# Expert tiles in two sets: thirteen that are certainly full begin while the last twelve batches are still being sorted

## The chip, the cores and the metric

The kernel runs on one core of a Trainium2 chip. The metric is the time on the device of one execution, in microseconds (us), as the median of several runs; beside it there is one profiled execution, from which all rows come. Engines are called PE (TensorE), DVE (VectorE), ACT (ScalarE), POOL (GpSimd) and SP (SyncE, which only starts transfers here).

## What is computed

32 batches of 128 tokens with 128 features pass a gated cross attention and then a gated layer of 8 experts, of which each token uses one:

```python
x = x + tanh(g_xattn) * xattn(ctx, ctx, layernorm(x), mask, W_merge, b_merge)   # per batch
def ffn(hidden):                                  # hidden = layernorm(x), 4096 tokens
    probs = softmax(hidden @ Wr)                  # 8 experts
    e, p_max = argmax(probs), max(probs)
    outs[e] = gelu(hidden @ W1[e] + b1[e], exact) @ W2[e] + b2[e]    # 128 -> 512 -> 128
    return p_max * outs[e]                        # that of the token's own expert
x = x + tanh(g_ffn) * ffn(layernorm(x))
```

All products are in float32.

## The kernel before

**Batch phase.** The batches go through in 8 groups `g` of G = 4. An order written out by hand (`for i in range(NG + 3)` on PE, `range(NG + 2)` on ACT and DVE) runs the stages of three groups beside each other: in step `i` scores of group `i`, mixing and merging of group `i-1`, routing of group `i-2`. For each group DVE finds the expert of each token (`largest` L644 up to `one_hot` L665), PE counts tokens before each token and before each group in one bank that sums over all groups (`ranks` L947, `counts` L961, both into `k_ps`), DVE turns that into a row number (`select_rank` L687, `place` L697), and POOL scatters the group's rows into a table in device memory, one indirect transfer for each batch (`scatter`, L389). The table has one region of 4096 + 128 rows for each expert, so a token's row number is known as soon as its own group is ranked. A row holds the 128 features, mean, variance, reciprocal deviation, gate, token number and shift.

**Table of tiles.** After group 7, DVE (L779 to L803) reads the 8 counts from the bank and works out for each of the 39 tiles (32 + 7, the most there can be) its expert `e_i`, its first row `st_i` and the row limit `skip`; a tile is 128 rows of one expert. Tiles of an expert that isn't full are moved back so that they end at its last row, and tokens that were done before are not written again. The wide steps work on 42 x 7 = 294 elements, the others on 7, 8 or 42. `then(...)` makes the next DVE instruction wait for the one inside.

**Tile phase.** SP reads the start into a register (`start_of` L301) and loads the tile `hx` (`load` L308), once all 32 scatters have landed (L314). ACT normalizes it (L528), PE transposes it (`turn` L1014), ACT copies it out (L535), PE multiplies by W1 (`up` L1024, four products), ACT applies gelu (L544), PE multiplies by W2 (`down` L1035). DVE copies gate and token number (`stage` L821), adds the bias to the residual (L823), copies the expert's two weight matrices to fixed places (`stage_weights` L833, L837), and adds up the result (`finish` L846, L848), which POOL scatters to the output (L422). PE's order for step `s` is `turn(s)`, `up(s-1)`, `down(s-2)`; DVE's is `stage(s)`, `stage_weights(s)`, `finish(s-4)`. W1's places are three (UN), those of W2 and `hx` six (STEP), those of the output three. Every six tiles DVE reads six expert numbers from memory into registers (`load_experts` L808), each with a check of its bounds:

```python
_, values = nc.values_load_multi_w_load_instructions(
    e_i[0:1, bass.ds(row, 1), 0:STEP]..., engines=(DVE,), min_val=0, max_val=E - 1)
```

On PE, ACT, DVE and SP the first nine tiles are written out and the other 30 are five turns of a loop (`Fori`) over six tiles; on POOL a loop runs over all. Before tile 0, when the tables are ready, PE runs 16 products whose results nobody reads (`warm_up` L975), and DVE copies the weights of tiles 0 to 2 (L853 to L855).

Of the kernel before, what the change touches and what calls it, by code (L numbers as in the profile page):

```python
# [21 lines left out]
P = 128  # L22
B, S, D = 32, 128, 128
E, F = 8, 512
# [9 lines left out]
LOOPS = (TILES - UN - 4) // STEP  # L34

FIRST = TILES - STEP * LOOPS

ROWS = -(-TILES // STEP)
LEAD = ROWS * STEP - TILES
# [10 lines left out]

WARM_UP = 16
# [13 lines left out]
def build(nc, x, ctx_n, ctx_t, mask, gates_b, wm_wr, w_1, w_2, b_2, out):  # L65
    with ExitStack() as stack:
# [35 lines left out]
        t_f = sb("t_f", [P, ROWS * STEP])  # L102
# [43 lines left out]

        cnt = sb("cnt", [P, E])
# [3 lines left out]
        zero8 = sb("zero8", [P, E])  # L151
        ctile = sb("ctile", [P, E])
        dcnt = sb("dcnt", [P, E - 1])
        past = sb("past", [P, ROWS * STEP, E - 1])
        tmp_a = sb("tmp_a", [P, ROWS * STEP, E - 1])
        tmp_b = sb("tmp_b", [P, ROWS * STEP, E - 1])
        ef = sb("ef", [P, ROWS * STEP])
        prior = sb("prior", [P, ROWS * STEP])
        nsel = sb("nsel", [P, ROWS * STEP])
        nsel2 = sb("nsel2", [P, ROWS * STEP])  # L160
        k1 = sb("k1", [P, ROWS * STEP])
        k128 = sb("k128", [P, ROWS * STEP])
        stf = sb("stf", [P, ROWS * STEP])
        thr = sb("thr", [P, ROWS * STEP])
        skip = sb("skip", [P, ROWS * STEP])
        e_i = sb("e_i", [P, ROWS, EROW], I32)
        st_i = sb("st_i", [P, ROWS * STEP], I32)
# [9 lines left out]
        oidx = [sb(f"oidx{u}", [P, 1], I32) for u in range(UN)]  # L177
        ob = [sb(f"ob{u}", [P, D]) for u in range(UN)]
# [67 lines left out]
        row_out = sem("row_out")  # L246
        probe_out = sem("probe_out")
        tables = sem("tables")
# [11 lines left out]
        store_begun = sem("store_begun")  # L260
        tile_out = [sem(f"tile_out{u}") for u in range(UN)]
# [5 lines left out]
        def tile(s, i):  # L267
            return s if i is None else i * STEP + s

        def lap(s, i, slots):  # L270

            return s // slots if i is None else i * (STEP // slots) + s // slots
# [4 lines left out]
        def _(sp):  # L277
# [22 lines left out]
            def start_of(s, i=None):  # L300
                return sp.value_load(st_i[0:1, bass.ds(tile(s + LEAD, i), 1)], min_val=0, max_val=E * REGION - P)  # L301

            def load(s, i, start):
                if s >= STEP:

                    sp.wait_ge(staged, tile(s, i) - (STEP - 1))
                    sp.wait_ge(normed_t, tile(s, i) - (STEP - 1))
# [12 lines left out]

        @block.gpsimd
        def _(pool):
# [28 lines left out]
            count_up(t_f[:, :], [[1, ROWS * STEP]], -LEAD, 0)  # L351
# [28 lines left out]
            def scatter(g):  # L380

                pool.wait_ge(slot_up, g + 1)
                pool.wait_ge(gate_up, g + 1)
                if g == 0:

                    pool.wait_ge(consts, 1)
                for j in range(G):
                    b = G * g + j
                    nc.gpsimd.indirect_dma_start(  # L389
                        out=table, out_offset=bass.IndirectOffsetOnAxis(ap=slot[:, b:b + 1].bitcast(U32), axis=0),  # L390
                        in_=rows[:, b, :], in_offset=None,
                        bounds_check=table_end, oob_is_err=True).then_inc(row_out, 16)
# [43 lines left out]
            for u in range(UN):  # L436
                pool.wait_ge(tile_out[u], 16 * (TILES // UN))

        @block.scalar
        def _(sc):  # L440
# [81 lines left out]
            def norm_tile(s, i=None):  # L522

                sc.wait_ge(tile_in[s % STEP], lap(s, i, STEP) * 16 + 16)
                if s >= UN:
                    sc.wait_ge(t_turned, tile(s, i) - (UN - 1))
# [4 lines left out]
            def turn_copy(s, i=None):  # L531
                sc.wait_ge(t_turned, tile(s, i) + 1)
                if s >= UN:
                    sc.wait_ge(up_done, tile(s, i) - (UN - 1))
                nc.scalar.copy(htt[s % UN][:, :], ht_ps[s % 2][:, 0:P]).then_inc(t_up, 1)  # L535

            def gelu(s, i=None):
                u = s % UN
                sc.wait_ge(up_done, tile(s, i) + 1)
                if s >= UN:  # L540
                    sc.wait_ge(dn_done, tile(s, i) - (UN - 1))
# [7 lines left out]
            for s in range(FIRST - 1):  # L549
                norm_tile(s + 1)  # L550
                turn_copy(s)
                if s >= 1:
                    gelu(s - 1)
            with sc.Fori(0, LOOPS) as i:
                for s in range(FIRST - 1, FIRST - 1 + STEP):
                    norm_tile(s + 1, i)
                    turn_copy(s, i)
                    gelu(s - 1, i)
            turn_copy(TILES - 1)
            gelu(TILES - 2)  # L560
            gelu(TILES - 1)

        @block.vector
        def _(dve):
# [143 lines left out]

            stats_q(0)
# [24 lines left out]
            for i in range(NG + 2):  # L734
# [6 lines left out]
                if i == 0:  # L741
# [4 lines left out]
                    last.then_inc(bias_up, 1)  # L746
                if 2 <= i:
# [6 lines left out]
                    one_hot(i - 2)  # L754
                if 1 <= i < NG + 1:
# [19 lines left out]
                if 2 <= i:  # L775
                    gate(i - 2)


            dve.wait_ge(counted, NG)  # L779
            then(nc.vector.tensor_tensor(cnt[:, :], k_ps[:, 0:E], base_f[:, :], ALU.subtract))  # L780
            nc.vector.tensor_tensor(dcnt[:, :], cnt[:, 1:E], cnt[:, 0:E - 1], ALU.subtract)
            then(nc.vector.tensor_scalar(cnt_i[:, :], cnt[:, :], float(P - 1), None, ALU.add))
            then(nc.vector.tensor_scalar(nt_i[:, :], cnt_i[:, :], P.bit_length() - 1, None, ALU.arith_shift_right))
            then(nc.vector.tensor_copy(nt[:, :], nt_i[:, :]))
            then(nc.vector.tensor_tensor_scan(ctile[:, :], nt[:, :], zero8[:, :], 0.0, ALU.add, ALU.add))

            wide = [P, ROWS * STEP, E - 1]
            then(nc.vector.tensor_tensor(past[:, :, :], t_f[:, :].unsqueeze(2).broadcast_to(wide),
                                         ctile[:, 0:E - 1].unsqueeze(1).broadcast_to(wide), ALU.is_ge))
            nc.vector.tensor_reduce(ef[:, :], past[:, :, :], AX, ALU.add)  # L790
            nc.vector.tensor_tensor(tmp_a[:, :, :], past[:, :, :], nt[:, 0:E - 1].unsqueeze(1).broadcast_to(wide), ALU.mult)
            then(nc.vector.tensor_tensor(tmp_b[:, :, :], past[:, :, :], dcnt[:, :].unsqueeze(1).broadcast_to(wide), ALU.mult))
            nc.vector.tensor_copy(e_i[:, :, 0:STEP], ef[:, :].rearrange("p (r t) -> p r t", r=ROWS))
            nc.vector.tensor_reduce(prior[:, :], tmp_a[:, :, :], AX, ALU.add)
            then(nc.vector.tensor_reduce(nsel[:, :], tmp_b[:, :, :], AX, ALU.add))

            nc.vector.tensor_scalar(nsel2[:, :], nsel[:, :], cnt[:, 0:1], None, ALU.add)
            then(nc.vector.tensor_tensor(k1[:, :], t_f[:, :], prior[:, :], ALU.subtract))
            then(nc.vector.tensor_scalar(k128[:, :], k1[:, :], 1.0, float(P), ALU.add, ALU.mult))
            nc.vector.tensor_tensor(stf[:, :], k128[:, :], nsel2[:, :], ALU.min)  # L800
            then(nc.vector.tensor_tensor(thr[:, :], k128[:, :], nsel2[:, :], ALU.subtract))
            nc.vector.scalar_tensor_tensor(st_i[:, :], ef[:, :], float(REGION), stf[:, :], ALU.mult, ALU.add)
            nc.vector.tensor_scalar(skip[:, :], thr[:, :], p_f[:, 0:1], SKIP, ALU.is_gt, ALU.mult).then_inc(tables, 1)  # L803


            experts = []

            def load_experts(row):  # L808
                _, values = nc.values_load_multi_w_load_instructions(
                    e_i[0:1, bass.ds(row, 1), 0:STEP].rearrange("p r t -> p (r t)"), engines=(mybir.EngineType.DVE,),  # L810
                    min_val=0, max_val=E - 1)
                experts[:] = values

            def stage(s, i=None):
                v = s % STEP
                e = experts[(s + LEAD) % STEP]
                dve.wait_ge(tile_in[v], lap(s, i, STEP) * 16 + 16)
# [264 lines left out]
```

## Time and profile before

| | |
|---|---|
| median of 3 runs (lowest to highest) | 167.68 us (167.49 to 168.21) |
| the profiled execution | 167.39 us, of which its span from the first to the last instruction 165.6 us |
| busy: PE, PE weight loads | 133.0 us (80%), 120.6 us (73%) |
| busy: DVE, ACT, POOL | 112.2 us (68%), 111.5 us (67%), 94.9 us (57%) |
| mean granted clock of PE | 0.951 of full speed |
| chain that ended last, by engine | PE 58%, issue 8%, DVE 8%, DMA 8%, POOL 5%, ACT 5% |

Busy shares are means over both phases; a busy PE is not PE at its peak, since products are pipelined. The granted clock is 1.00 at 2.4 GHz and 0.50 at 1.2 GHz. "Issue" in the chain is time in which an engine waited for nothing that the profile shows, such as for register instructions, which are not recorded as busy.

### The profile page before, as it was taken

The page shows a single profiled execution, that of the slowest core. Times are in us where ns is not written, and L with a number is a line of the kernel's source. Part 1 is how long each engine was busy: PE and PEld are TensorE (multiplying, and loading weights), DVE is VectorE, ACT ScalarE, POOL GpSimd, SP SyncE. Part 2 cuts the span into 40 slices and gives each one's busy share as a digit, 9 for nine tenths or more (in the row PEclk, how much of TensorE's full clock was granted, in tenths as well). Part 3 has the DMA queues.
Part 4 walks back from the last instruction along what each step waited for, and adds up shares of the span by engine and source line. Part 5 has one row for each costly group of instructions (what it writes and reads, how often), then busy time and mean ns, then how long its engine had stood idle before and what let it go on. Part 6 is the DMA issues. An engine that isn't in the chain of part 4 may idle for free.

```text
span 165.6 us, 4530 instructions
## 1 busy us (share of the span) xinstructions
PE 133.0 (80%) x1082; PEld 120.6 (73%) x1082; DVE 112.2 (68%) x524; ACT 111.5 (67%) x382; POOL 94.9 (57%) x128
## 2 busy tenths in 40 slices
PE   0487699898898894139699999999999999999500
PEld 0255488797897873013599999999999999999400
DVE  1668956987897988855377489299397595895200
ACT  3745558989988643200698898888888888987200
POOL 8788883177667677772006628547357277276510
PEclk9999999999999999656999999999999999999975
DMA  4899999961111111211323313213123132011000
GB/s 128 244 381 422 419 448 425 386 174 54 39 66 33 54 50 52 68 50 35 81 60 87 88 40 93 67 50 93 41 71 92 40 81 76 16 32 50 9 0 0
DMA packets 11998, 19.44 MB, mean 117 GB/s; under 512 B 2225, under 2 KB 8884, under 8 KB 11344
## 3 DMA queue, kind: packets, MB, share of 16 engines
q1 hardware_dynamic: 9680, 14.92, 26.4%
q0 software_dynamic: 2304, 4.37, 8.0%
q8 instruction: 5, 0.08, 0.2%
q14 instruction: 9, 0.07, 0.2%
HBM read 14.36 MB, written 5.37 MB: 119 GB/s over the span
## 4 chain that ended last, share of the span: by engine, by line
PE 58%; issue 8%; DVE 8%; DMA 8%; POOL 5%; ACT 5%; SPq 3%; POOLq 0%; ACTq 0%; DVEq 0%
PE bank L1035 21%; PE bank L1024 21%; PE bank L924 6%; DMA xs<-in_x 5%; POOL table L389 4%; PE bank L909 3%; PE bank L1014 3%; DVE st L628 3%; ACT ms L471 2%; SPq L282 2%; PE bank L898 2%; DMA table<-rows,slot 1%; DMA hx<-table 1%; PE bank L882 1%; POOL out L422 1%
## 5 line engine op out<-in xcount | busy, mean ns | idle before, releaser
L422 POOL DMA_INDIRECT out<-ob,oidx x39 | 41.1, 1053 | 41.0 <-DVE ob L848 29.9
L544 ACT ACTIVATE act<-bank,w1s 128x128 f32<-128x128 f32 x156 | 44.5, 369 | 9.5 <-PE bank L1024 8.2
L1035 PE MATMUL bank<-w2s,act 128*128 128x128 f32 x312 | 41.4, 276 | 0.6 <-ACT act L544 0.6
L389 POOL DMA_INDIRECT table<-rows,slot x32 | 31.7, 990 | 17.6 <-issue 14.3
L1024 PE MATMUL bank<-htt,w1s 128*128 128x128 f32 x312 | 41.2, 275 | 0.0
L1035 PEld LDWEIGHTS bank<-w2s,act 128*128 128x128 f32 x312 | 38.0, 192 | 0.9 <-ACT act L544 0.9
L1024 PEld LDWEIGHTS bank<-htt,w1s 128*128 128x128 f32 x312 | 37.9, 192 | 0.0
L528 ACT ACTIVATE hln<-hx 128x128 f32<-128x128 f32 x39 | 19.8, 507 | 12.2 <-DMA hx<-table 12.1
L833 DVE COPY w1s<-w 128x516 f32 x39 | 18.1, 463 | 5.8 <-issue 3.0
L821 DVE COPY gp<-hx 128x2 f32<-128x2 f32 x39 | 6.3, 162 | 17.0 <-issue 15.3
L837 DVE COPY w2s<-w 128x512 f32 x39 | 16.2, 416 | 0.0
L447 ACT ACTIVATE qn<-xs,nmr,r 128x128 f32<-128x128 f32 x32 | 13.6, 483 | 2.4 <-DVE nmr L591 2.4
L848 DVE SCALAR_TENSOR_TENSOR ob<-bank,gp,xz 128x128 f32<-128x128 f32 x39 | 13.3, 341 | 2.7 <-PE bank L1035 2.6
L823 DVE SCALAR_TENSOR_TENSOR xz<-b,hx 128x128 f32<-128x128 f32 x39 | 13.4, 343 | 0.0
L462 ACT ACTIVATE prob<-bank,nmax 128x128 f32<-128x128 f32 x32 | 11.3, 366 | 1.3 <-DVE nmax L598 1.2
L924 PEld LDWEIGHTS bank<-ms,cn 128*128 128x128 f32 x64 | 8.6, 208 | 4.6 <-issue 4.6
L1014 PE MATMUL bank<-ident,hln 128*128 128x128 f32 x39 | 10.7, 275 | 1.4 <-ACT hln L528 1.4
L924 PE MATMUL bank<-ms,cn 128*128 128x128 f32 x64 | 9.9, 302 | 2.3 <-ACT ms L471 2.1
L898 PE MATMUL bank<-ct,qt 128*128 128x128 f32 x64 | 10.5, 317 | 1.2 <-ACT qt L454 1.1
L578 DVE BATCH_NORM_STATS2 st<-xs 128x6 f32<-128x128 f32 x32 | 6.9, 277 | 6.3 <-DMA xs<-in_x 6.2
L898 PEld LDWEIGHTS bank<-ct,qt 128*128 128x128 f32 x64 | 9.4, 225 | 2.4 <-issue 1.4
L909 PE MATMUL bank<-wms,prob 128*128 128x128 f32 x64 | 9.6, 297 | 1.8 <-DVE wms L613 1.8
(116 smaller groups left out, 206.1 us busy)
## 6 DMA issues: line engine op xcount, KB each, us to landing
hx<-table SPq DMA_DIRECT2D x39, 67.0 KB, 1.8
w<-in_w SPq DMA_DIRECT2D x1, 2064.0 KB, 17.7
w<-in_w SPq DMA_DIRECT2D x1, 2048.0 KB, 21.9
xs<-in_x SPq DMA_DIRECT2D x1, 1024.0 KB, 8.1
ct<-in_ctx_t SPq DMA_DIRECT2D x1, 1024.0 KB, 11.4
cn<-in_ctx_n SPq DMA_DIRECT2D x1, 1024.0 KB, 13.4
out<-ob,oidx POOLq DMA_INDIRECT x39, 2.3
table<-zrow SPq DMA_DIRECT2D x1, 536.0 KB, 25.2
```

The costliest lines, as they stand in the source:

```text
L389: nc.gpsimd.indirect_dma_start(out=table, out_offset=bass.IndirectOffsetOnAxis(ap=slot[:, b:b + 1].bitcast(U32), axis=0), in_=rows[:, b, : ...
L422: nc.gpsimd.indirect_dma_start(out=out, out_offset=bass.IndirectOffsetOnAxis(ap=oidx[u][:, 0:1].bitcast(U32), axis=0), in_=ob[u][:, :], in ...
L528: nc.scalar.activation(hln[s % UN][:, :], h[:, 0:D], ACT.Identity, bias=h[:, C_SHIFT:C_SHIFT + 1], scale=h[:, C_RSTD:C_RSTD + 1]).then_inc ...
L544: last = nc.scalar.activation(act[u][:, cs], up_ps[u][:, cs], ACT.Gelu, bias=w1s[u][:, F + c:F + c + 1])
L833: nc.vector.tensor_copy(w1s[s % UN][:, :], w1[:, bass.ds(e, 1), :].rearrange("p o f -> p (o f)")).then_inc(w1_staged, 1)
L837: nc.vector.tensor_copy(w2s[v][:, :], w2[:, bass.ds(e, 1), :].rearrange("p o f -> p (o f)")).then_inc(w2_staged, 1)
L898: last = nc.tensor.matmul(s_ps[g % 2][:, js], qt[:, g % 2, js], ct[:, G * g + j, :], start=False, stop=(j == G - 1), skip_group_check=True)
L909: last = nc.tensor.matmul(m_ps[:, js], prob[:, g % 2, js], wms[:, g % 2, js], start=True, stop=True)
L924: last = nc.tensor.matmul(y_ps[:, js], cn[:, G * g + j, :], ms[:, g % 2, js], start=False, stop=(j == G - 1), skip_group_check=True)
L1014: nc.tensor.transpose(ht_ps[s % 2][:, 0:P], hln[s % UN][:, :], ident[:, :]).then_inc(t_turned, 1)
L1024: last = nc.tensor.matmul(up_ps[u][:, cs], w1s[u][:, cs], htt[u][:, :], start=True, stop=True)
L1035: last = nc.tensor.matmul(dn_ps[u][:, 0:D], act[u][:, cs], w2s[s % STEP][:, cs], start=(c == 0), stop=(c == FC - 1))
```

## The change

The 39 tiles become two sets. Of the first GA = 5 groups' 2560 tokens at least 2560 / 128 - 7 = 13 tiles are full, whatever the routing. These NA = 13 are set A: their experts and starts come from the counts after group 4 (`count_first`, `table_first_experts`, `table_first_starts`), they need only the first 20 scatters, and have no row limit. The other NB = 26 tiles, set B, hold what is left of each expert. Their table is worked out in five parts, which DVE runs between the first tiles. All loops are written out. PE's 16 products without use are gone, as are the weights of tiles 1 and 2 ahead of the loop; the load of expert numbers has no check of bounds any more. The output has six places (NO) in place of three.

```diff
-LOOPS = (TILES - UN - 4) // STEP
+GA = 5
+NA = GA * G - (E - 1)
+NB = TILES - NA
+NO = 6
...
-        ht_ps = [bank[1], bank[6]]
+        ht_ps = [bank[1], bank[0]]
-        dn_ps = [bank[5], bank[7], bank[0]]
+        dn_ps = [bank[7], bank[5], bank[6]]
...
# SP
-            sp.wait_ge(tables, 1)
+            sp.wait_ge(tables_a, 1)
             starts = [start_of(s) for s in range(UN)]
             sp.wait_ge(zero_out, 16)
-            sp.wait_ge(row_out, 16 * B)
-            for s in range(FIRST):
-                load(s, None, starts[s] if s < UN else start_of(s))
-            with sp.Fori(0, LOOPS) as i:
-                for s in range(FIRST, FIRST + STEP):
-                    load(s, i, start_of(s, i))
+            sp.wait_ge(row_out_a, 16 * GA * G)
+            for s in range(NA):
+                load(s, starts[s] if s < UN else start_of(s))
+            sp.wait_ge(tables_b, 1)
+            sp.wait_ge(row_out_b, 16 * (B - GA * G))
+            for s in range(NA, TILES):
+                load(s, start_of(s))
...
# POOL: one more count_up (t_end) at the start; stores written out
-            with pool.Fori(0, TILES // UN) as i:
-                for u in range(UN):
-                    pool.wait_ge(tile_done, i * UN + (u + 1))
-                    pool.sem_inc(store_begun, 1)
-                    store(i * UN + u, u)
+            for s in range(TILES):
+                pool.wait_ge(tile_done, s + 1)
+                store(s, s % NO)
...
# DVE
+            def count_first():
+                dve.wait_ge(counted, GA)
+                nc.vector.tensor_tensor(cnt_a, k_ps[:, 0:E], base_f, ALU.subtract).then_inc(counts_read, 1)
+            def table_first_experts():
+                dve.wait_ge(counts_read, 1)
+                then(nc.vector.tensor_copy(cnt_ai, cnt_a))
+                then(nc.vector.tensor_scalar(full_i, cnt_ai, P.bit_length() - 1, None, ALU.arith_shift_right))
+                then(nc.vector.tensor_copy(full, full_i))
+                nc.vector.tensor_scalar(step_a, full, -float(P), float(REGION), ALU.mult, ALU.add)
+                then(nc.vector.tensor_tensor_scan(upto_a, full, zero8, 0.0, ALU.add, ALU.add))
+                then(nc.vector.tensor_tensor(past_a, wide_of(t_f, RA * STEP), wide_by(upto_a, RA * STEP), ALU.is_ge))
+            def table_first_starts():
+                nc.vector.tensor_reduce(ef_a, past_a, AX, ALU.add)
+                then(nc.vector.tensor_tensor(tmp_s, past_a, wide_by(step_a, RA * STEP), ALU.mult))
+                nc.vector.tensor_copy(e_ai[:, :, 0:STEP], ef_a)
+                then(nc.vector.tensor_reduce(sum_a, tmp_s, AX, ALU.add))
+                nc.vector.tensor_tensor(st_ai, sum_a, t_end[:, 0:RA * STEP], ALU.add).then_inc(tables_a, 1)
+            def tiles_taken():        # 4 short operations on 8 elements, each in then()
+            def count_all():          # as count_first, for counted >= NG
+            def tiles_left():         # 6 short operations, 5 of them in then()
+            def table_experts():      # past in then(), ef, first_b in then(), e_i      (210 or 30 elements)
+            def table_windows():      # rows_b, tmp_b in then(), step_b in then(), tmp_a in then()
+            def table_limits():       # nsel, prior in then(), nsel2, k128 in then()
+            def table_starts():       # stf, thr in then(), st_i, skip -> tables_b
...
+                    table_row, engines=(mybir.EngineType.DVE,), min_val=0, max_val=E - 1,
+                    skip_runtime_bounds_check_because="experts are sums of seven comparisons")
...
             # step i of the batch phase, after row_max
+                if i == GA + 2:
+                    count_first()
             # after one_hot(i - 2)
+                if i == NG + 1:
+                    dve.wait_ge(w_in, 48)
+                    dve.wait_ge(tables_a, 1)
+                    load_experts(e_ai[0:1, 0, 0:STEP])
+                    stage_weights(0)
             # after gate(i - 2)
+                if i == GA + 2:
+                    table_first_experts()
+                if i == GA + 3:
+                    table_first_starts()
+                    tiles_taken()
-            (L779 to L803, the table; weights of tiles 0 to 2; the loops)
+            count_all()
+            stage(0)
+            for s in range(TILES + 4):
+                if 1 <= s < TILES:
+                    next_experts(s)          # load_experts at s = 6, 12, 13, 19, 25, 31, 37
+                    stage(s)
+                    stage_weights(s)
                 if s >= 4:
                     finish(s - 4)
+                if s == 1: tiles_left()
+                if s == 2: table_experts()
+                if s == 3: table_windows()
+                if s == 4: table_limits()
+                if s == 5: table_starts()
...
# PE
             def ranks(g):
+                if g == GA:
+                    pe.wait_ge(counts_read, 1)
...
             # step i, after scores(i)
+                if i == GA + 2:
+                    counts(i - 3)
-                if i >= 3:
+                if i >= 3 and i != GA + 2:
                     counts(i - 3)
...
-            pe.wait_ge(tables, 1)
-            warm_up()
+            pe.wait_ge(x1_up, NG)
+            pe.wait_ge(x1_t_up, NG)
+            pe.wait_ge(shifted, NG)
...
             def down(s):
+                if s == 2:
+                    pe.wait_ge(counts_read, 2)
```

Index brackets `[:, :]` are left out in the lines above, and the waits in the tile functions that differ only by a loop's counter. `finish` copies the token number in set A, in place of adding `skip` to it.

## Rows read from the trace of the kernel before

**Rows 1.** Chain that ended last, in order: start us, us, what.

```profile
20.50 2.05 PE bank L924 x8
...
74.99 2.40 DMA table<-rows,slot
77.61 0.36 SPq L308
78.16 1.92 DMA hx<-table
...
86.35 0.89 PE bank L1024 x8
...
152.59 0.89 PE bank L1024 x8
```

**Rows 2.** Timeline of PE: start us, us, instruction, idle before it and releaser.

```profile
56.67 0.22 PE L968 MATMUL bank<-hot,ones_b 128*128 128x24 bf16 x3
...
72.94 6.03 PE L975 MATMUL bank<-ones_b 128*128 128x512 bf16 x16 [5.88 <-DVE skip L803]
...
80.05 0.33 PE L1014 MATMUL bank<-ident,hln 128*128 128x128 f32 x1 [1.08 <-ACT hln L528]
...
91.87 1.06 PE L1024 MATMUL bank<-htt,w1s 128*128 128x128 f32 x8
```

**Rows 3.** Timeline of DVE, end of the batch phase and the table.

```profile
59.86 0.23 DVE L706 TENSOR_SCALAR rows<-lrec,tg 128x4 f32<-128x4 f32 x1
60.39 0.19 DVE L644 TENSOR_REDUCE lmax<-bank 128x4 f32<-128x32 f32 x1 [0.30 <-PE bank L943]
...
61.90 0.69 DVE L620 TENSOR_TENSOR rows<-bank,xs 128x512 f32<-128x512 f32 x1 [0.35 <-PE bank L924]
...
64.23 0.23 DVE L706 TENSOR_SCALAR rows<-lrec,tg 128x4 f32<-128x4 f32 x1
65.07 0.19 DVE L644 TENSOR_REDUCE lmax<-bank 128x4 f32<-128x32 f32 x1 [0.61 <-PE bank L943]
...
65.97 0.24 DVE L665 TENSOR_TENSOR hot<-cand,cmax 128x32 bf16<-128x32 f32 x1
66.56 0.19 DVE L687 TENSOR_TENSOR rsel<-bank,hot 128x32 f32<-128x32 f32 x1 [0.35 <-PE bank L957]
...
67.44 0.16 DVE L780 TENSOR_TENSOR cnt<-bank,base_f 128x8 f32<-128x8 f32 x1
...
68.68 0.47 DVE L788 TENSOR_TENSOR past<-t_f,ctile 128x294 f32<-128x294 f32 x1
...
72.64 0.24 DVE L803 TENSOR_SCALAR skip<-thr,p_f 128x42 f32<-128x42 f32 x1
```

**Rows 4.** Timeline of DVE, first instructions after expert loads, and of two later tiles.

```profile
75.85 0.43 DVE L833 COPY w1s<-w 128x516 f32 x1 [2.96 <-issue]
...
83.35 0.17 DVE L821 COPY gp<-hx 128x2 f32<-128x2 f32 x1 [2.20 <-issue]
...
107.53 0.17 DVE L821 COPY gp<-hx 128x2 f32<-128x2 f32 x1 [2.71 <-issue]
...
108.94 0.15 DVE L821 COPY gp<-hx 128x2 f32<-128x2 f32 x1
...
114.56 0.15 DVE L821 COPY gp<-hx 128x2 f32<-128x2 f32 x1
```

**Rows 5.** Timeline of POOL, the twentieth scatter.

```profile
59.57 0.97 POOL L389 DMA_INDIRECT table<-rows,slot  x1 [0.30 <-issue]
```

**Rows 6.** Timeline of SP, tile loads; the time runs over all issues of the row.

```profile
77.61 1.41 SPq L308 DMA_DIRECT2D hx<-table  x3
...
79.77 1.42 SPq L308 DMA_DIRECT2D hx<-table  x2
```

**Rows 7.** Stretches: length, busy us by engine (instructions), PE clock, DMA share, GB/s.

```profile
68.00:70.00 2.00, 0.00 (x0) 0.00 (x0) 1.86 (x7) 0.00 (x0) 1.39 (x3) 0.50 0.11 36
76.00:78.00 2.00, 2.00 (x7) 0.72 (x6) 1.96 (x6) 0.00 (x0) 0.00 (x0) 0.54 0.10 34
```

More of the change, by code:

```diff
@@ L259, in build, with row_of @@
         tile_done = sem("tile_done")
-        store_begun = sem("store_begun")
-        tile_out = [sem(f"tile_out{u}") for u in range(UN)]
+        tile_out = [sem(f"tile_out{u}") for u in range(NO)]
         def load_of(g):
             return next(i for i, (a, b) in enumerate(LOADS) if a <= g < b)
[L267 to L272, printed above, removed]
+        def row_of(s):
+            return (s // STEP, s % STEP) if s < NA else ((s - NA) // STEP, (s - NA) % STEP)
         block = stack.enter_context(nc.Block())
@@ L548, in _ @@
             norm_tile(0)
-            for s in range(FIRST - 1):
-                norm_tile(s + 1)
-                turn_copy(s)
+            for s in range(TILES + 1):
+                if s + 1 < TILES:
+                    norm_tile(s + 1)
+                if s < TILES:
+                    turn_copy(s)
                 if s >= 1:
                     gelu(s - 1)
[L554 to L561, printed above, removed]
         @block.vector
@@ new lines, in _, with load_experts, next_experts @@
+            experts = []
+            def load_experts(table_row):
+                _, values = nc.values_load_multi_w_load_instructions(
+                    table_row, engines=(mybir.EngineType.DVE,), min_val=0, max_val=E - 1,
+                    skip_runtime_bounds_check_because="experts are sums of seven comparisons")
+                experts[:] = values
+            def next_experts(s):
+                row, t = row_of(s)
+                if s and t == 0:
+                    if s == NA:
+                        dve.wait_ge(tables_b, 1)
+                    load_experts((e_ai if s < NA else e_i)[0:1, row, 0:STEP])
@@ L806, in _ @@
[L806 to L817, printed above, removed]
-                if s >= STEP:
-                    dve.wait_ge(tile_done, tile(s, i) - (STEP - 1))
-                nc.vector.tensor_copy(gp[v][:, :], hx[v][:, C_GATE:C_TOK + 1])
-                nc.vector.scalar_tensor_tensor(xz[v][:, :], b2[:, bass.ds(e, 1), :].rearrange("p o f -> p (o f)"),
-                                               hx[v][:, C_GATE:C_GATE + 1], hx[v][:, 0:D], ALU.mult,
-                                               ALU.add).then_inc(staged, 1)
@@ L851, in _ @@
-            dve.wait_ge(tables, 1)
-            dve.wait_ge(w_in, 48)
-            load_experts(0)
-            for s in range(UN):
-                stage_weights(s)
-            for s in range(FIRST):
-                if s and (s + LEAD) % STEP == 0:
-                    load_experts((s + LEAD) // STEP)
-                stage(s)
-                if s >= UN:
+                if i == GA + 2:
[3 more added lines that the diff above has]
+                    tiles_taken()
@@ L863, in _ @@
                     finish(s - 4)
-            with dve.Fori(0, LOOPS) as i:
-                load_experts(i + (FIRST + LEAD) // STEP)
-                for s in range(FIRST, FIRST + STEP):
-                    stage(s, i)
-                    stage_weights(s, i)
-                    finish(s - 4, i)
-            for s in range(TILES - 4, TILES):
-                finish(s)
+                if s == 1:
+                    tiles_left()
+                if s == 2:
+                    table_experts()
+                if s == 3:
+                    table_windows()
+                if s == 4:
+                    table_limits()
+                if s == 5:
+                    table_starts()
         @block.tensor
@@ L970, in counts @@
                 last.then_inc(counted, 1)
-            def warm_up():
-                for _ in range(WARM_UP):
-                    nc.tensor.matmul(bank[7][:, :], ones_b[:, :], ones_b[:, :].unsqueeze(1).broadcast_to([P, G, P]),
-                                     start=True, stop=True)
             pe.wait_ge(consts, 1)
@@ L1037, in down @@
                 last.then_inc(dn_done, 1)
-            for s in range(FIRST):
-                turn(s)
-                if s >= 1:
+            for s in range(TILES + 2):
+                if s < TILES:
+                    turn(s)
+                if 1 <= s <= TILES:
                     up(s - 1)
@@ L1044, in _ @@
                     down(s - 2)
-            with pe.Fori(0, LOOPS) as i:
-                for s in range(FIRST, FIRST + STEP):
-                    turn(s, i)
-                    up(s - 1, i)
-                    down(s - 2, i)
-            up(TILES - 1)
-            down(TILES - 2)
-            down(TILES - 1)
 def kernel(x, ctx_1024, mask_BxSxS2_bk1, g_xattn, g_ffn, L0_xattn_W_merge, L0_xattn_b_merge, L0_ffn_Wr, L0_ffn_W1,
```

253 lines of the change are left out of this document (156 added, 97 removed).

## The prediction

> **What bounds the kernel now.** I read the chain that ended last first, then the timeline of each engine where the two phases meet. In the tile phase the chain is PE alone: from the first product by W1 of tile 3 to that of tile 38 it takes 152.59 - 86.35 = 66.24 us for 35 tiles, 1.893 us a tile without a gap [rows 1]. Nothing in the change touches that pace, so the end of the kernel is the moment at which PE runs its tiles in an unbroken row, plus the rest. I follow tile 6, whose product by W1 starts at 91.87 [rows 2]: where that comes earlier, and no later tile waits, the end comes earlier by as much.
>
> Before it lies a gap. The last routing work ends with the read of the counts at 67.60 [rows 3], and the first transpose of a tile starts at 80.05 [rows 2]. Two things fill the 12.45 us side by side: DVE's table, 67.44 to 72.88 [rows 3], and POOL's scatters, the last of which starts at 74.99 and takes 2.40 to land; then come SP's load at 77.61 and the row's way into the core [rows 1]. The scatters end last: PE's 16 idle products, 6.03 us from 72.94, are covered by them [rows 2]. So moving the table alone would give nothing; what counts is that set A waits for only 20 scatters, the last of which starts at 59.57 [rows 5] and has landed at about 62.
>
> **The change, part by part.** I move DVE's rows along.
>
> *Counts after group 4.* `count_first` is one operation of 0.16 like L780 [rows 3]. PE's counting products come ahead of `mix`; three of the four take 0.22 [rows 2], so I take 0.3 for all, and all of it as delay of the logits for which DVE waits. Between 0 and 0.35 it would hardly matter. `gate` of group 5 then ends at 59.86 + 0.23 + 0.3 = 60.4.
>
> *First table.* A short operation in `then` costs 0.2 from start to start: L780 to L788 are six in 68.68 - 67.44 = 1.24 [rows 3]. `table_first_experts` has five (1.05) and a comparison on 126 elements, between 0.16 (8 elements) and 0.47 (294); in proportion 0.3. Together 1.35, to 61.75; there `largest` stood at 60.39, so the shift is 1.36. At `residual` DVE idles for 0.35 [rows 3], which takes that much of it: the shift is 1.0, and the second `gate` ends at 64.46 + 1.0 = 65.5. `table_first_starts` has two reductions, a product of 126 elements and two short ones, 1.15 by the same prices, so `tables_a` is up at 66.6. `tiles_taken` is four short ones, 0.8, to 67.4. Behind it wait the last `largest` (before at 65.07, after 0.61 of idle time) and all routing of group 7: `one_hot`, which ended at 66.21 [rows 3], ends at 68.55. This queue on DVE is the price of the early table, about 2.35 us on the path.
>
> *Loading expert numbers, now ahead of the last group's ranks.* Checked loads of six numbers leave DVE idle for 2.96, 2.20 and 2.71 us [rows 4]. What the unchecked one takes no row shows. SP issues three loads with starts already in registers in 1.41, (1.41 - 0.33) / 2 = 0.54 apart, and two with a checked read between in 1.42, 1.09 apart [rows 6]; one checked number thus costs 0.55. So the bounds are 0.55 (the reads are one trip, and the checks were the rest) and 2.5 (checks are free). I take 1.5, the middle: 0.55 for one and 2.5 for six make some 0.4 for each number more, of which I give half to the check. The Trainium skill, "Runtime: NRT & Kernel Launch", Instruction fetch mechanics, has about 200 ns for each register loaded from device memory; an estimate by that is 1.2 for six, and the sum below would be about 6.2 in place of 6.0. No run here shows it.
>
> Behind the load wait the weights of tile 0 (0.75), then `select_rank` to the reading of all counts, 67.60 - 66.56 = 1.04 [rows 3]: 68.55 + 1.5 + 0.75 = 70.8, and 71.85. POOL's last group waits for its gates until about 71.6, and its queue is not idle long before (group 6 keeps it until 71); the twelve late scatters land near 79, while SP asks for them at tile 13. That is hidden.
>
> *Tile 0.* SP has `tables_a` at 66.6, three checked reads (1.65), and 77.61 to 79.5 was issue and landing: tile 0 is in at 70.2, normalized at 70.7. ACT's table load (before at 66.1 to 67.4) moves by 2.35, to 69.75, and is hidden. PE is free when the counting products of group 7 are through, 0.5 after `select_rank` starts: 71.3. The first transpose starts at about 71.4, not 80.05: 8.65 us earlier.
>
> *Giving back.* Now DVE sets the pace, as tiles 1 to 5 have their weights copied between parts of the second table. A tile costs DVE 1.40: (114.56 - 108.94) / 4 [rows 4], split by its instructions into 0.34 for `stage`, 0.72 for the weights and 0.33 for `finish`. The second table's 24 operations cost what the old one's 17 did, 72.88 - 67.44 = 5.4: the wide ones have 210 elements in place of 294, some 0.09 less each, and the additional ones are short. From 71.85: `stage(0)` 0.34; five tiles at 1.06; two `finish` at 0.33; the table 5.35; 83.5. Then the load of experts 1.5, `stage` and W1 of tile 6, 0.76: 85.8. PE could start tile 6 at about 85.9.
>
> *PE's clock.* The 16 products go. The granted clock was 0.50 from 68 on, with nothing on PE, and rose late in the stretch 76 to 78 (0.54 in the mean of 0.50 and 1.00: at 77.84), 4.9 us after the products began [rows 7]. Early in the kernel eight products took 2.05, against 0.89 later [rows 1], so I price a tile at the low level at 4.3. With 4.9 us of work at the low level from 72.4, PE has done two products by W1 and a half by W2 at 77.3; at 1.893 each it then reaches tile 6 at 85.7. That is a tie with DVE: the cold start is covered by the table work, with no cover to spare.
>
> *The rest.* From tile 7 on DVE needs 1.40, PE 1.893. Loads at tiles 12 and 13 lie close: DVE has W1 of tile 13 ready 7 x 1.40 + 2 x 1.5 = 12.8 after tile 6, PE wants it 13.25 after. No wait, but a load above 1.72 makes one. Later loads are six apart: 8.4 + 1.5 against 11.36. Written-out loops give PE nothing, since its pace has no step at the loop's turns. More places for the output: nothing, as PE sets the end.
>
> Sum: tile 6 at 85.85 in place of 91.87, 6.0 us. The profiled execution of 167.39 becomes 161.4 (span 165.6 to 159.6). The median before is 0.29 above the profiled execution, so I forecast 161.7 as a median.
>
> **Rivals.**
>
> *The load of experts costs nearly what it did* (2.5). Then the first transpose is at 72.4, tile 6 at 87.9, and tile 13 waits: 7 x 1.40 + 5.0 = 14.8 against 13.25, 1.55 more. The gain is 4.0 - 1.5 = 2.5: 165.2. For it: a straight-line load was no cheaper than one at a loop's turn [rows 4]. Against it: twelve checking instructions go. Chance 0.16, with all between 163.2 and 166.
>
> *PE's clock stays low in DVE's stretch*: the change becomes a loss. Six tiles at 4.3 take PE from 72.4 to 98.2, 6.3 later than before: 174. It decides the sign where the low level lasts to about 88, since each us of it beyond 77.3 costs 1 - 1.893/4.3 = 0.56. For it: the 16 products are gone, and PE waits for DVE at each of these tiles, 2.4 to 2.9 apart, for 1.9 of work. Against it: at the low level 4.3 of work fill such a step, so PE has no gap until the clock has risen, as before 77.84 [rows 7]. The Trainium skill, "TensorE: Matmul & The Clock Gate", HAM oscillation, tells of a kernel that falls back to the lower level at each tile's wait; by that rule the time would be this rival's. Chance 0.08.
>
> *Everything early is eaten*: DVE's stretch takes longer by 5 to 7 us (table parts, each step waiting for ACT or POOL), so that tile 6 is where it was: within 0.8 of 167.7. DVE has about 17 us of priced work from 68.55 to 85.85; it would have to be a third dearer. Chance 0.07.
>
> *More gain*: load at 0.55 and a clock that has not fallen, because the routing work moves later and tiles follow sooner. DVE then has tile 6 at 83.95, and PE can follow: 7.9 less, 159.8. Chance 0.11.
>
> **How the numbers follow.** The forecast (160.4 to 163.2) has 0.58. A change below 0.5% (0.8 us) can't be told from none here. Faster by more: 0.58 + 0.16 + 0.11 - 0.01 = 0.84; within: 0.07; slower: 0.09. The range leaves out the loss, no change and the ends, and reaches from the best case to the dear load: 159.8 to 165.6.
>
> **What would show it.** First transpose near 71.4; DVE idle for about 1.5 ahead of the first `stage_weights` and of `stage(6)`; W1 of tile 6 ready and its product started near 85.9; clock 0.50 until about 77; no PE gap at tiles 12 and 13; 1.893 a tile from there. Wrong, if the load takes over 1.7, if the clock is still 0.50 at 82, or if DVE's gaps in tiles 1 to 5 end on something other than its own queue.

## The result, and the profile after

| | before | after |
|---|---|---|
| median (lowest to highest) | 167.80 us (167.49 to 168.21, 4 runs) | 159.62 us (158.84 to 160.08, 4 runs) |
| profiled execution, its span | 167.39, 165.6 us | 159.19, 157.5 us |
| mean granted clock | 0.951 | 0.945 |

The ratio of the times is 0.951 (0.948 to 0.954): 8.2 us less, where 6.0 was forecast. The median lies 0.18 below the low end of the range. The forecast had the sign, and the start of set A as its cause, right. The tie of DVE and PE that it saw at tile 6 did not come, and the end of the kernel, which it put at nothing, gave 0.5 us.

The page of the kernel after: span, busy time and share of each engine, and PE's granted clock in 40 slices.

```profile
span 157.5 us, 4066 instructions
PE 128.2 (81%) x1061; PEld 120.9 (77%) x1066; DVE 118.0 (75%) x542; ACT 111.7 (71%) x382; POOL 94.2 (60%) x129
PEclk9999999999999999755999999999999999999965
```

The clock still falls between the phases, for a few slices only. The chain that ended last has one piece on this page, the last store, so the reading goes by timelines. First PE, answering to [rows 2]: start, length, instruction, idle time before it and its releaser.

```profile
71.10 0.77 PE L1093 MATMUL bank<-ident,hln 128*128 128x128 f32 x2 [0.97 <-ACT hln L546]
71.91 2.08 PE L1103 MATMUL bank<-htt,w1s 128*128 128x128 f32 x8
...
84.10 1.06 PE L1103 MATMUL bank<-htt,w1s 128*128 128x128 f32 x8
...
144.66 1.06 PE L1103 MATMUL bank<-htt,w1s 128*128 128x128 f32 x8
```

The first transpose moved from 80.05 to 71.10, 8.95 us earlier; the product of tile 6 from 91.87 to 84.10, 7.77 earlier. So the tile phase's cold start gives back 1.2 us of what the early start wins. From tile 6 to tile 38 (144.66) a tile takes 60.56 / 32 = 1.893 us, as before. The view by lines shows that no product by W1 ever waits on PE (third column: idle time before):

```profile
L1103 PE MATMUL bank<-htt,w1s 128*128 128x128 f32 x312 | 42.9, 282 | 0.0
L1116 PE MATMUL bank<-w2s,act 128*128 128x128 f32 x312 | 41.3, 275 | 0.3 <-ACT act L562 0.3
```

DVE's timeline answers to [rows 3] and [rows 4]:

```profile
59.95 0.17 DVE L735 CAST cnt_ai<-cnt_a 128x8 int32<-128x8 f32 x1
...
61.26 0.19 DVE L656 TENSOR_REDUCE lmax<-bank 128x4 f32<-128x32 f32 x1
...
62.26 0.68 DVE L632 TENSOR_TENSOR rows<-bank,xs 128x512 f32<-128x512 f32 x1
...
65.67 0.18 DVE L747 TENSOR_TENSOR st_ai<-sum_a,t_end 128x18 int32<-128x18 f32 x1
...
67.48 0.19 DVE L677 TENSOR_TENSOR hot<-cand,cmax 128x32 bf16<-128x32 f32 x1
...
68.76 0.43 DVE L831 COPY w1s<-w 128x516 f32 x1 [1.09 <-issue]
...
70.51 0.23 DVE L759 TENSOR_TENSOR cnt<-bank,base_f 128x8 f32<-128x8 f32 x1
...
82.53 0.17 DVE L819 COPY gp<-hx 128x2 f32<-128x2 f32 x1 [0.60 <-issue]
...
82.92 0.43 DVE L831 COPY w1s<-w 128x516 f32 x1
```

SP issues tile 0's load 2.3 us after the starts of set A are there at 65.67 + 0.18 = 65.85:

```profile
68.19 1.41 SPq L327 DMA_DIRECT2D hx<-table  x3
```

The two expert loads leave DVE idle for 1.09 and 0.60 us, where the checked ones left 2.96, 2.20 and 2.71 [rows 4]. W1 of tile 6 is ready at 82.92 + 0.43 = 83.35, 0.75 before PE starts its product. The clock answers to [rows 7]; the columns are the stretch, its length, busy us by engine, PE's clock, DMA share and GB/s.

```profile
64.00:66.00 2.00, 1.34 (x12) 1.25 (x12) 1.83 (x14) 0.79 (x3) 1.39 (x3) 0.77 0.10 34
66.00:68.00 2.00, 0.27 (x4) 0.19 (x4) 1.50 (x10) 0.63 (x2) 1.70 (x2) 0.50 0.21 73
...
74.00:76.00 2.00, 2.00 (x14) 2.00 (x14) 1.93 (x8) 1.96 (x8) 1.39 (x3) 0.67 0.41 85
76.00:78.00 2.00, 2.00 (x21) 2.00 (x20) 1.90 (x9) 1.78 (x8) 0.96 (x1) 1.00 0.48 135
```

The clock fell earlier than before (0.77 in 64 to 66, which by the mean of 1.00 and 0.50 is at 65.1; before, 0.90 in 66 to 68, at 67.6) and rose at 75.3 (0.67 in 74 to 76), 3.4 us after the first product at 71.91. The end of the kernel:

```profile
148.15 0.35 DVE L849 SCALAR_TENSOR_TENSOR ob<-bank,gp,xz 128x128 f32<-128x128 f32 x1 [1.08 <-PE bank L1116]
148.78 0.97 POOL L442 DMA_INDIRECT out<-ob,oidx  x1 [0.53 <-DVE ob L849]
```

The same two in the kernel before:

```profile
155.91 0.35 DVE L848 SCALAR_TENSOR_TENSOR ob<-bank,gp,xz 128x128 f32<-128x128 f32 x1 [1.08 <-PE bank L1035]
...
157.08 0.97 POOL L422 DMA_INDIRECT out<-ob,oidx  x1 [0.53 <-issue]
```

The last sum is 7.76 us earlier than before, as tile 6 is, but the last store 8.30: from the end of the sum to the store it is 0.28, and was 0.82. So the gain is 7.77 at tile 6 and 0.54 at the end.

### The profile page after: what moved, and what is told of

It is laid out like the page before. It is cut to its first block and busy times, and to the rows that moved or that the text cites. A ratio compares the mean times of both kernels' runs of the same rounds, so it can differ in the third digit from the quotient of the medians.

```text
span 157.5 us, 4066 instructions
## 1 busy us (share of the span) xinstructions
PE 128.2 (81%) x1061; PEld 120.9 (77%) x1066; DVE 118.0 (75%) x542; ACT 111.7 (71%) x382; POOL 94.2 (60%) x129
## 5 line engine op out<-in xcount | busy, mean ns | idle before, releaser
L442 POOL DMA_INDIRECT out<-ob,oidx x39 | 39.7, 1019 | 33.0 <-DVE ob L849 31.2
L409 POOL DMA_INDIRECT table<-rows,slot x32 | 32.4, 1012 | 18.2 <-issue 14.3
L1103 PE MATMUL bank<-htt,w1s 128*128 128x128 f32 x312 | 42.9, 282 | 0.0
L1103 PEld LDWEIGHTS bank<-htt,w1s 128*128 128x128 f32 x312 | 39.5, 198 | 0.3 <-ACT htt L553 0.3
L835 DVE COPY w2s<-w 128x512 f32 x39 | 19.3, 496 | 0.0
L553 ACT COPY htt<-bank 128x128 f32<-128x128 f32 x39 | 10.8, 277 | 0.2 <-PE bank L1093 0.2
```

Source lines behind the costliest of these rows:

```text
L409: nc.gpsimd.indirect_dma_start(out=table, out_offset=bass.IndirectOffsetOnAxis(ap=slot[:, b:b + 1].bitcast(U32), axis=0), in_=rows[:, b, : ...
L442: nc.gpsimd.indirect_dma_start(out=out, out_offset=bass.IndirectOffsetOnAxis(ap=oidx[u][:, 0:1].bitcast(U32), axis=0), in_=ob[u][:, :], in ...
L835: nc.vector.tensor_copy(w2s[v][:, :], w2[:, bass.ds(e, 1), :].rearrange("p o f -> p (o f)")).then_inc(w2_staged, 1)
L1103: last = nc.tensor.matmul(up_ps[u][:, cs], w1s[u][:, cs], htt[u][:, :], start=True, stop=True)
```

## The experiments

The start of the batch phase's last steps moves by up to 0.8 us from one profile to another, so single profiles are compared from `one_hot(7)` on or between tiles. "Group" is the set of kernels that shared the runs of the kernel before.

**The twelve late scatters put back in front.** SP waits for all 32 ahead of tile 0.

```diff
             sp.wait_ge(row_out_a, 16 * GA * G)
+            sp.wait_ge(row_out_b, 16 * (B - GA * G))
             for s in range(NA):
```

> The changed kernel, but SP waits for all 32 scatters ahead of tile 0, as before the change. Theory A (the gain comes from set A waiting for 20 scatters only): the last scatter starts at 75.8 and takes 2.4 to land, so tile 0 is in at about 80.5 and the first transpose at 81, 10 us later than in the changed kernel: 168 to 170, no better than before the change. Theory B (a good part of the gain comes from the loops written out, the unchecked loads and the table split over the tiles): below 165.

169.49 us (169.16 to 170.03), ratio 1.013 (1.007 to 1.019). PE's timeline, and a stretch with the clock:

```profile
80.80 0.93 PE L1093 MATMUL bank<-ident,hln 128*128 128x128 f32 x2 [10.32 <-ACT hln L546]
81.60 2.08 PE L1103 MATMUL bank<-htt,w1s 128*128 128x128 f32 x8
...
94.50 1.06 PE L1103 MATMUL bank<-htt,w1s 128*128 128x128 f32 x8
```

```profile
86.00:88.00 2.00, 2.00 (x18) 2.00 (x17) 1.90 (x9) 1.39 (x6) 0.00 (x0) 0.88 0.26 64
```

The first transpose is back at 80.8 and the gain is gone, with the early table, the unchecked loads and the written-out loops all in place. The small loss lies in a cold start: the clock is at 0.50 until 86.5, 4.9 us after the first product, and from tile 0 to tile 6 it takes 94.50 - 81.60 = 12.90 us, where it took 11.06 before.

**The checks of the expert load put back.**

```diff
-                    table_row, engines=(mybir.EngineType.DVE,), min_val=0, max_val=E - 1,
-                    skip_runtime_bounds_check_because="experts are sums of seven comparisons")
+                    table_row, engines=(mybir.EngineType.DVE,), min_val=0, max_val=E - 1)
```

> The changed kernel with the bounds checks of the expert loads back. Theory A (the unchecked load is a main reason why the gain is larger than forecast): each load leaves DVE idle for 2.2 to 2.7 us in place of 1.09 and 0.60. W1 of tile 6, ready at 83.35 in the changed kernel, comes about 3.1 later, where PE has 0.75 us of slack; tile 13 then waits for two loads in a row, 7 x 1.40 + 5 against 13.25. In all 3 to 4 us more than the changed kernel, 162.5 to 163.7. Theory B (loads lie beside PE's work, and the checks are worth nothing): within 0.8 us of the changed kernel, 159 to 160.4.

163.34 us (162.83 to 164.57), ratio 0.977 (0.970 to 0.984): 3.7 us slower than the kernel after. DVE's timeline, the two loads:

```profile
71.01 0.51 DVE L830 COPY w1s<-w 128x516 f32 x1 [2.81 <-issue]
...
86.38 0.17 DVE L818 COPY gp<-hx 128x2 f32<-128x2 f32 x1 [2.19 <-issue]
```

and PE's:

```profile
87.31 1.13 PE L1102 MATMUL bank<-htt,w1s 128*128 128x128 f32 x8 [1.84 <-issue]
```

The checks cost 2.81 - 1.09 = 1.72 and 2.19 - 0.60 = 1.59 for six numbers, some 0.27 a number. Both come through: from `one_hot(7)` to tile 6 it takes 2.7 us longer than in the kernel after, the 3.31 less what DVE had in hand, and PE waits 1.84 at tile 6. PE has no gap at tiles 12 and 13, which the dear-load rival had: there DVE idles 1.56 and 1.84 at the loads, and 7 x 1.40 + 3.40 = 13.20 is just within PE's 13.25. The rest of the 3.7 is at the end. The last load, at tile 37, holds DVE up again, the sums behind it come close together, and POOL's queue is still behind at the last store:

```profile
144.30 0.17 DVE L818 COPY gp<-hx 128x2 f32<-128x2 f32 x1 [2.14 <-issue]
...
151.54 0.35 DVE L848 SCALAR_TENSOR_TENSOR ob<-bank,gp,xz 128x128 f32<-128x128 f32 x1 [1.08 <-PE bank L1115]
```

```profile
153.05 0.97 POOL L442 DMA_INDIRECT out<-ob,oidx  x1 [0.30 <-issue]
```

From the end of the sum to the store it is 1.16, not 0.28.

**More DVE work ahead of tile 6.** Four operations without use on 210 elements behind `table_starts`.

```diff
                     table_starts()
+                    for _ in range(4):
+                        then(nc.vector.tensor_tensor(extra, past, wide_by(dcnt, RB * STEP), ALU.mult))
```

> The changed kernel with four more operations on 210 elements, one waiting for the other, on DVE behind the last part of the second table: 1.6 us ahead of tile 6. Theory A, as forecast (DVE sets the pace up to tile 6): all 1.6 us come through, about 161.2. Theory B (PE sets the pace from tile 1 on, and DVE is 0.75 ahead of it at tile 6): PE waits 0.85 us at tile 6, about 160.4. A DVE that has more slack than that: 159.6.

160.80 us (160.59 to 161.53), ratio 0.961 (0.957 to 0.966). DVE's timeline, then PE's:

```profile
84.52 0.17 DVE L820 COPY gp<-hx 128x2 f32<-128x2 f32 x1 [0.96 <-DVE extra L955]
...
84.91 0.42 DVE L832 COPY w1s<-w 128x516 f32 x1
```

```profile
85.43 1.13 PE L1106 MATMUL bank<-htt,w1s 128*128 128x128 f32 x8 [1.13 <-ACT htt L554]
```

`stage(6)` is 84.52 - 82.53 = 1.99 later than in the kernel after, tile 6 only 85.43 - 84.10 = 1.33: the first 0.7 disappear in DVE's slack. So in the kernel after DVE is ahead of PE by 0.7 us, and PE's cold start sets tile 6.

**A clock that does not fall.** 23 products without use (512 columns, bf16) in PE's gaps from step 8 of the batch phase to the first transpose.

```diff
+            def keep_warm(n):
+                for _ in range(n):
+                    nc.tensor.matmul(bank[7], ones_b, ones_b.unsqueeze(1).broadcast_to([P, G, P]), start=True, stop=True)
...
# 1 behind ranks(6), 2 ahead of step 9's work, 8 ahead of ranks(7), 8 ahead of counts(7)
             pe.wait_ge(shifted, NG)
+            keep_warm(4)
```

> The changed kernel with 23 idle products of PE (512 columns, bf16) in its gaps from the end of the batch phase to tile 0. Theory A (the clock stays at 1.00, and PE at the low level had set the pace up to tile 6, 12.2 us from the first product by W1 of tile 0 to that of tile 6 against 11.06 before the change): tile 6 comes 0.75 us earlier, where DVE then is the limit, about 158.9. Theory B (DVE sets the pace in any case): no change, 159.6. Theory C (the products delay the last routing work, or the clock falls all the same and each takes twice as long): 160 to 161.

159.17 us (158.84 to 160.03), ratio 0.952 (0.948 to 0.957): not to be told from the kernel after by time. Its stretch of 70 to 72, and PE's tile 6:

```profile
70.00:72.00 2.00, 1.78 (x11) 0.70 (x11) 1.90 (x12) 1.21 (x4) 1.21 (x2) 1.00 0.57 151
```

```profile
83.69 1.13 PE L1117 MATMUL bank<-htt,w1s 128*128 128x128 f32 x8 [0.46 <-issue]
```

The clock is 1.00 throughout. Tile 6 is 0.41 earlier (0.65 counted from `one_hot(7)`), and PE now waits for DVE, whose copy of W1 ends at 83.16 + 0.42 = 83.58. The cold start alone is worth only that much, since DVE is next.

**Tile 0's load ahead of the other starts.** SP reads one start and issues its load before it reads the next two.

```diff
             sp.wait_ge(tables_a, 1)
-            starts = [start_of(s) for s in range(UN)]
...
-                load(s, starts[s] if s < UN else start_of(s))
+                load(s, start_of(s))
```

> The changed kernel, but SP starts the transfer of tile 0 after the first start is read, not after three. Theory A (tile 0's transfer ended last ahead of the first transpose: the table of set A is up at 65.85, SP needs 2.3 us for three reads, and the counting products are through by 70.1): transfer at 67.1, first transpose at about 70.2 in place of 71.1; at tile 6, W1 is ready at 83.35, so of the 0.9 us 0.75 remain: 158.9. Theory B (the last routing work ended last): no change, 159.6.

159.46 us (158.82 to 159.85), ratio 0.948 (0.944 to 0.952): by time not to be told from the kernel after. PE's first and seventh product by W1, and the clock:

```profile
71.56 2.04 PE L1102 MATMUL bank<-htt,w1s 128*128 128x128 f32 x8
...
84.50 1.06 PE L1102 MATMUL bank<-htt,w1s 128*128 128x128 f32 x8
```

```profile
76.00:78.00 2.00, 2.00 (x17) 2.00 (x17) 1.92 (x10) 1.34 (x5) 1.28 (x2) 0.86 0.24 73
```

From the start of `one_hot(7)` (68.12 here) to the first product it is 3.44 us, not 4.43 (4.21 in a second profile of the kernel after), so tile 0's transfer did end last. But the clock rises 5.0 us after that product (0.86 in 76 to 78), and tile 6 gains 0.24 of the 0.99.

**The kernel before with written-out loops.** SP, POOL, DVE, ACT and PE; nothing else changed.

```diff
-            with pool.Fori(0, TILES // UN) as i:
-                for u in range(UN):
...
+            for s in range(TILES):
+                pool.wait_ge(tile_done, s + 1)
+                store(s, s % UN)
```

> The kernel before the change, with all its loops written out and nothing else. Theory A (a written-out loop gives PE nothing; POOL's stores no longer pay for the loop's registers, 0.54 us between the last sum and its store): 0.5 us less, 167.1. Theory B (the turns of the loops cost DVE and PE time, about 0.4 us at each of five): 165 to 166. Theory C, as forecast: 167.6.

167.68 us (167.08 to 169.06, 12 runs) against 168.15 in its group, ratio 0.998 (0.995 to 1.001). Time can't tell it from no change, but the timeline of its end shows the 0.54:

```profile
156.24 0.35 DVE L837 SCALAR_TENSOR_TENSOR ob<-bank,gp,xz 128x128 f32<-128x128 f32 x1 [1.08 <-PE bank L1018]
...
156.87 0.97 POOL L419 DMA_INDIRECT out<-ob,oidx  x1 [0.53 <-DVE ob L837]
```

From the end of the sum to the store 0.28, as in the kernel after. From tile 0 to tile 6 it takes 11.06 us, as before.

**The kernel before without its 16 products.** One line, `warm_up()`, goes.

> The kernel before the change without the 16 idle products. Theory A (a cold start costs what it cost in the changed kernel, 12.19 - 11.06 = 1.13 us from tile 0 to tile 6): 168.8. Theory B (it costs the forecast's 4.9 us of work at the low level, 0.56 us for each): 170.3. Theory C (PE's start is hidden by other engines): 167.7.

170.09 us (168.82 to 170.85), ratio 1.013 (1.009 to 1.016): 1.9 us slower. Tile 0 to tile 6 takes 93.21 - 80.69 = 12.52, against 11.06. Its clock rises at 84.8, 4.1 us after the first product:

```profile
82.00:84.00 2.00, 2.00 (x11) 2.00 (x11) 0.48 (x2) 1.20 (x5) 0.00 (x0) 0.50 0.21 44
84.00:86.00 2.00, 2.00 (x17) 2.00 (x16) 1.10 (x4) 1.76 (x7) 0.00 (x0) 0.81 0.25 63
```

A cold start at tile 0 costs 1.46 us up to tile 6, and the 16 products were worth that in the kernel before. The kernel after pays 12.19 - 11.06 = 1.13 of it.

**Everything at once, and its parts.** First: warm products, tile 0's load first, `tiles_taken` moved behind the last group, and the parts of the second table after tiles 2, 4, 6, 8 and 10 in place of 1 to 5.

```diff
                     table_first_starts()
-                    tiles_taken()
...
-                if s == 1:
-                    tiles_left()
                 if s == 2:
+                    tiles_taken()
+                    tiles_left()
+                if s == 4:
                     table_experts()
# table_windows, table_limits, table_starts at 6, 8, 10 in place of 3, 4, 5
```

> The changed kernel with four edits together: 23 idle products, tile 0's transfer after the first read, the four operations on tiles taken moved behind the last group, and the parts of the second table after tiles 2, 4, 6, 8 and 10. Theory A (the start is set by the counts of group 7 and tile 0's transfer, both about 1 us earlier; DVE keeps 1.9 us a tile until tile 10): first product by W1 of tile 0 at 70.9, tile 6 at 82, 2 us earlier than in the changed kernel: 157.5. Theory B (DVE's queue still ends last at some tile up to 13): 158.5 to 159.5.

158.48 us (157.71 to 159.24), ratio 0.944 (0.940 to 0.947). PE has a gap ahead of tile 1's transpose, on ACT's norm: tile 1's load is now behind its own checked read.

```profile
72.07 0.33 PE L1106 MATMUL bank<-ident,hln 128*128 128x128 f32 x1 [0.80 <-ACT hln L545]
```

Then three kernels in one group: the kernel after again, as control,

> The changed kernel once more, unaltered, as the measure for the other kernels of this group: 159.6.

160.06 us (159.57 to 161.32, 6 runs), ratio 0.957 (0.953 to 0.961). The kernel after with the moved table parts alone,

> The changed kernel with the four operations on tiles taken moved behind the last group, and the parts of the second table after tiles 2, 4, 6, 8 and 10. Theory A (tile 0's transfer and PE's cold start set the pace up to tile 6; DVE has slack): the last ranks come 0.8 us earlier and DVE's slack at tile 6 grows, with no effect on the time: that of the unaltered changed kernel, within 0.3 us. Theory B, as forecast (DVE's queue sets the pace up to tile 6): tile 6 comes some 2 us earlier for DVE, 157.6 to 158.5.

160.26 us (159.30 to 160.35), ratio 0.955 (0.954 to 0.957): no different. PE has no wait from its first product to tile 6 (84.22), so its cold start sets that and not DVE's queue. DVE itself gained less than was moved, as the first load of experts leaves it idle for longer than the 1.09 of the kernel after:

```profile
68.89 0.43 DVE L831 COPY w1s<-w 128x516 f32 x1 [1.51 <-issue]
```

In the kernels with all edits it is 1.46 and 1.47. Why the same load takes longer there stays open. And all the edits, but SP reads the starts of tiles 0 to 2 in one load without checks:

```diff
-            starts = [start_of(s) for s in range(UN)]
+            _, starts = nc.values_load_multi_w_load_instructions(
+                st_ai[0:1, 0:UN], engines=(mybir.EngineType.SP,), min_val=0, max_val=E * REGION - P,
+                skip_runtime_bounds_check_because="starts are sums inside the regions")
```

> The kernel with all four edits, where SP now reads the starts of tiles 0 to 2 in one load without a check of bounds. Theory A (what ended last ahead of the first products is the second tile's transfer, 0.8 us of waiting): first product by W1 of tile 0 some 0.6 earlier than with reads one by one, about 2 us earlier at tile 6 than in the changed kernel: 2 us less than that. Theory B (DVE or ACT ends last there): 1.1 us less than the changed kernel.

157.95 us (157.26 to 158.30), ratio 0.942 (0.939 to 0.944), 2.1 below the control: the fastest kernel here. PE's timeline:

```profile
71.80 1.16 PE L1119 MATMUL bank<-htt,w1s 128*128 128x128 f32 x8 [0.16 <-ACT htt L555]
...
82.88 1.06 PE L1119 MATMUL bank<-htt,w1s 128*128 128x128 f32 x8
```

Tile 0 to tile 6 is 11.08 us, at full clock and with no wait for DVE. Tile 6 is 1.22 earlier than in the kernel after (84.10), 1.64 earlier than in the control's profile (84.52); the rest of the 2.1 no row shows. Alone, the warm clock gave 0.41 at tile 6, where PE then waited for DVE, and the moved table parts gave nothing: each hid behind the other. What SP's one read gives alone was not tried.

## Why the prediction was right, and where it was wrong

- **Only 20 scatters**: right. With all 32 awaited nothing of the gain is left (169.49).
- **First table**: its own price was right (59.95 to 61.26, 1.31 against 1.35). The move of the counts cost nothing (0.3 forecast), and `residual` was 0.36 later than before, not 1.0: the wait ahead of it took up more than priced. `one_hot(7)` ended at 67.67, 1.46 later than before, against 2.35.
- **Load of expert numbers**: 1.09 and 0.60 measured, 1.5 forecast, within the bounds of 0.55 and 2.5. Half of the increment for the check was too little; with checks the same loads take 2.81 and 2.19. The price is not fixed: with the table parts moved the first load took 1.46 to 1.51. The Trainium skill, "Runtime: NRT & Kernel Launch", Instruction fetch mechanics, has about 200 ns for each register loaded from device memory, an estimate of 1.2 for six; these six numbers lie in a tile on the core, and of the two loads one, 1.09, is near it and the other, 0.60, is half. By the forecast's own terms that estimate would have made the gain about 6.4, not 6.2, as PE, at 85.4, would have been the later of the two.
- **Tile 0**: 71.10 for 71.4, but by another chain, so the near hit is luck. `count_all` was 1.1 earlier than forecast, and SP's three reads took 2.3 us, not 1.65, so that its first load issued only at 68.19; tile 0's transfer ended last and not the counting products. The run with tile 0's load first shows it (0.99 earlier).
- **"Giving back", the tie of DVE and PE at tile 6**: the step that failed. DVE had W1 of tile 6 at 83.35, not 85.8: 1.1 from the earlier `count_all`, 0.9 from the second load, 0.4 from the tiles and the table between. PE was there at 84.10, not 85.7: 0.5 from an earlier first product, 0.8 from the clock, which rose after 3.4 us and not 4.9 (1.5 x 0.56 by the forecast's own factor), and 0.3 from that factor, both worked out below. No tie: PE alone set tile 6, with 0.7 us in hand on DVE, as the run with extra DVE work shows.
- **"The rest", more output places and loops: nothing**: missed by 0.54. The store of the last tile comes sooner. The kernel before with written-out loops has the same 0.28 with its three places, so it is the loop, not the places. Which of its instructions (the wait on a register's value, or the count of begun stores) was not tried apart.
- **The rivals.** Dear load: the load was not dear. With checks back it gives 163.3, not 165.2: tile 13 has no wait, and the last store is late instead. Clock low in DVE's stretch: the opposite of what came. PE had no wait at any tile before the clock rose, and where it did wait later (1.84 at tile 6 with the checks back, 0.46 with the warm products) the clock stayed at 1.00. The fall back that the Trainium skill tells of ("TensorE: Matmul & The Clock Gate", HAM oscillation) was not seen at waits of this length; the kernel told of there waits longer at each tile. All eaten: no. More gain: its time (159.8) came out by luck. Its second load came (0.60), but the clock did fall.

The clock's two terms in the step that failed. The 4.9 was read off the 16 products of the kernel before and taken as fixed. It is not: the profiles that begin the tile phase cold, and in which PE has no wait from tile 0 to tile 6, show this (us):

| kernel | first product to the rise | tile 0 to tile 6 |
|---|---|---|
| after, table parts moved | 2.9 | 11.94 |
| after | 3.4 | 12.19 |
| after, again | 3.7 | 12.31 |
| before, without the 16 products | 4.1 | 12.52 |
| after, all 32 scatters awaited | 4.9 | 12.90 |
| after, tile 0's load first | 5.0 | 12.94 |

Why the rise differs stays open; that it came early in the kernel after is luck. From the first row to the last, each us at the low level costs 1.00 / 2.1 = 0.48. The forecast's 0.56 came from 2.05 against 0.89 [rows 1]. Those are two kinds of length, as PE's timeline of the kernel before shows:

```profile
20.50 2.05 PE L924 MATMUL bank<-ms,cn 128*128 128x128 f32 x8 [0.34 <-ACT ms L471]
22.33 1.04 PE L882 MATMUL bank<-ident,qn 128*128 128x128 f32 x4
```

The 2.05 is the whole length of eight products, 1.06 for those of a later tile; the 0.89 is the step from one start to the next, here 1.83. The trace also gives the clock as 1.00 in this early stretch, so it is no sure row of the low level. The difference, 3.4 x (0.56 - 0.48), is the 0.3 above.

In sum: 6.0 forecast, 1.75 more at tile 6, 0.54 more at the last store, 8.3 on the last store's start, 8.2 in the time.

## What to carry to other kernels

An early start is worth what the last of its conditions allows: find which transfer ends the wait, split the work by it, and check that the moved planning work does not come to the front in its place. Two engines that arrive within a microsecond of each other each show little when improved alone; put the cures together in one run before giving either up. A straight-line load of several registers without checks is worth trying wherever an engine's queue waits for it.

## What was not expected of the hardware

- Six bounds checks on DVE cost 1.6 to 1.7 us, more than the load itself (0.60 and 1.09, and up to 1.51 in other kernels here).
- In the loop of the kernel before, the last store stood 0.82 us behind its sum, and 0.28 with the loop written out.
- 23 products in PE's gaps kept the granted clock at 1.00 through the change of phases; without them it was at 0.50 for some 10 us, yet that cost only 0.9 to 1.9 us of the tile phase (11.94 to 12.94 from tile 0 to tile 6, against 11.06).
- From the first tile product to the rise of the clock it took 2.9 to 5.0 us in kernels that differ little.
